# Graph attention layer 0: row weights copied once per group to a PSUM bank, and one bank fewer for turned one-hots

## The chip, the cores and the metric

The kernel runs on one core of a Trainium2 chip as one program. Its time is the device time of one execution in microseconds (us). TensorE (PE in the profile, its weight loads PEld), VectorE (DVE), ScalarE (ACT) and GpSimd (POOL) each work through an instruction list of their own in order, and wait for one another by semaphores. SBUF is the on-chip working memory; PSUM has eight banks, into which TensorE writes its products, and which VectorE and ScalarE can read and write.

## The reference

Four graph layers follow one another, each added to its input and normalised. The change touches layer 0 alone, a graph attention layer on 6250 nodes, 100,000 edges sorted by destination, and 8 heads of 32 features:

```
h = x @ W                                        # 256 features = 8 heads x 32
e = leaky_relu(a_src[src] + a_dst[dst], 0.2)     # one score per edge and head
alpha = exp(e - max over the edges of dst) / (sum over the edges of dst)
out[dst] += h[src] * alpha                       # sum over the edges of dst
x = layernorm(x + relu(out + bias))
```

## The kernel before, in words

Layer 0 works through the edges in 832 steps of 128 edges, 16 steps to a group, so 52 groups. A step belongs to one tile of 128 destination nodes (a "rank"), and there are 49 of these. A step is:

1. GpSimd issues an indirect DMA (line 1031) that gathers the 128 source rows of 256 features and 8 source scores to `rows0`, a ring of 48 steps (three groups). Before a gather that reuses a slot it waits until the product of 48 steps earlier is done.
2. VectorE multiplies the row's 8 heads with the edge's 8 weights, in place (line 1354). The weights have by then replaced the row's 8 scores; they are read with a stride of zero over the 32 features of a head.
3. TensorE multiplies the row block with the step's one-hot matrix (line 1312, "product"), into one of four PSUM banks.
4. VectorE adds the bank to the sums of the rank (line 1337), three steps later in its list than the multiplication of the same step.

The weights of a group come from a "chain" that runs one group ahead, spread over the 16 places k = 0 to 15 of the group before. Its parts stand in the lists between the steps' own instructions: on VectorE in `chain_vector` (first a minimum on the gathered scores, line 1210, which waits for all 16 gathers of the group; at k = 3, 6 and 11 scans that find the running maximum; at k = 13 and 14 the exponent), on ScalarE in `chain_scalar` and on TensorE in `chain_tensor`. ScalarE's last part (k = 14, line 1114) writes exp into the rows; line 1354 waits for it.

The part of the chain that the change touches turns the one-hot matrices. For each quarter c = 0 to 3 of a group ScalarE makes four one-hots (lines 1073 and 1076), TensorE transposes them into a PSUM bank (`turn_hots`, line 1149), ScalarE copies the bank to SBUF (`keep_hot`, line 1085), and TensorE multiplies the copies with the destination scores (`dst_scores`, line 1161). There are two banks, `psum[4]` and `psum[5]`, for even and odd quarters, so that turn c waits for the copy of quarter c - 2. In TensorE's list the turns stand at the end of k = 1, 3, 5 and 6; in ScalarE's list the copies stand at k = 2, 4, 6 and 7, behind whatever ScalarE does at these places (at k = 6 three small copies, lines 1134 to 1136, that wait for VectorE's scans of k = 6). The next product on TensorE stands behind the turn, and the score products of quarters 0, 1, 2 and 3 come at k = 3, 5, 7 and 8.

When a rank ends, its sums are closed over the next eight steps (`close_vector`, lines 943 to 983, and `close_scalar`). All of this is put down by hand in Python loops; no scheduler moves it. Layers 1 and 2 (gathers on line 1416) and layer 3 (gathers on line 1886) follow when the last rank of layer 0 is closed.

Of the kernel before, what the change touches and what calls it, by code (L numbers as in the profile page):

```python
# [9 lines left out]
ALU = mybir.AluOpType  # L10
# [3 lines left out]
P = 128  # L14
NODES = 6250
EDGES = 100000
FEAT = 256
# [8 lines left out]
GROUPS = -(-STEPS // GROUP)  # L26
# [12 lines left out]
ROW0 = FEAT + HEADS0  # L39
# [84 lines left out]
def bcast(ap, axis, shape):  # L124
    return ap.unsqueeze(axis).to_broadcast(shape)
# [134 lines left out]
def build(nc, io):  # L260
    ctx = ExitStack()
    with ctx:
# [3 lines left out]
        def signal(name, by=1):  # L266
            return Signal(ctx.enter_context(nc.semaphore(name)), by)
# [29 lines left out]
        psum = [ctx.enter_context(nc.psum_tensor(f"bank{k}", [P, 512], F32)) for k in range(8)]  # L297
# [47 lines left out]
        s_weighted, s_scaled = signal("rows_weighted"), signal("sums_scaled")  # L345
        s_denscaled = signal("denominators_scaled")
        s_chain = {n: signal(f"{n}_chain") for n in ("vector", "tensor", "scalar")}
        s_far, s_hot4 = signal("distance_made"), signal("four_hots_made")
        s_mixed, s_reverse = signal("message_mixed"), signal("reverse_scaled")
        s_mean, s_bias, s_residual = signal("mean_made"), signal("bias_added"), signal("residual_added")  # L350
# [533 lines left out]
        S, H, D = GROUP, HEADS0, HEAD0_DIM  # L884
        W0_ROW = FEAT + H + 1
        BANKS0, LAG0 = 4, 3
        rows0 = reg_x[:, 0:3 * S * W0_ROW].rearrange("p (s f) -> p s f", f=W0_ROW)
        hots0 = reg_a[:, 0:2 * S * P].rearrange("p (s f) -> p s f", f=P)
        hots_t = reg_a[:, 2 * S * P:2 * S * P + 1024].rearrange("p (s f) -> p s f", s=2)
# [13 lines left out]
        step_masks, tails, states, begins = (cut(2 * P, rows=1) for _ in range(4))  # L903
        assert at_b[0] <= 7488
        level = small[0:1, 400:400 + 4 * H].rearrange("p (k f) -> p k f", k=2)
        bank_t, bank_3, bank_d, bank_c = (psum[4], psum[5]), psum[6][:, 0:3 * P], psum[6][:, 3 * P:4 * P], psum[7]

        h0_a = a_order.named("middle_clear start_clear end_clear")
        h0_v = v_order.named("level begins ones src_less src_below src_at")
        h0_p = p_order.named("src_idx")  # L910
        src_below = reg_w[:, 1280:1280 + POSITIONS]
# [76 lines left out]
        def close_scalar(e, i):  # L988
# [19 lines left out]
        ch_a = s_chain["scalar"].named(  # L1008
            "upright hot0 kept3 hot1 kept_hot0 step_masks hot2 kept_tails kept_hot1 hot3 begins kept_hot2 kept_hot3 "
            "begin_col part shrink weights", GROUPS)  # L1010
        far0 = s_far.take(STEPS_PAD)
        weighted0 = s_weighted.take(STEPS_PAD)
# [3 lines left out]
        def group0(g):  # L1016
            return rows0[:, g % 3 * S:(g % 3 + 1) * S, :], slice(g * S, (g + 1) * S)
# [47 lines left out]
        def chain_scalar(e, g, k, ahead):  # L1065
# [13 lines left out]
            def keep_hot(c):  # L1079
                e.wait_ge(*ch_t.at(f"hots{c}", g))  # L1080
                if c >= 2:
                    e.wait_ge(*ch_t.at(f"dst{c - 2}", g))
                elif g:
                    e.wait_ge(*ch_t.at(f"dst{c + 2}", g - 1))
                e.copy(hots_t[:, c % 2, :], bank_t[c % 2][:, :]).then_inc(*ch_a.done(f"kept_hot{c}"))  # L1085

            if ahead:
                if k == 0:
# [33 lines left out]
            if k == 2:  # L1122
                keep_hot(0)
            if k == 4:
# [3 lines left out]
                                                      h=H)).then_inc(*ch_a.done("kept_tails"))  # L1128
# [12 lines left out]
        def chain_tensor(e, g, k, ahead):  # L1141
            def turn_hots(c):
                e.wait_ge(*ch_a.at(f"hot{c}", g))
                if c >= 2:
                    e.wait_ge(*ch_a.at(f"kept_hot{c - 2}", g))
                elif g:
                    e.wait_ge(*ch_a.at(f"kept_hot{c + 2}", g - 1))
                for n in range(4):
                    t = e.transpose(bank_t[c % 2][:, n * P:(n + 1) * P], hots0[:, (g * S + 4 * c + n) % (2 * S), :],  # L1149
                                    ident[:, :])  # L1150
                t.then_inc(*ch_t.done(f"hots{c}"))

# [12 lines left out]
            if ahead:  # L1165
                if k == 1:
                    e.wait_ge(*ch_a.at("upright", g))
                    e.wait_ge(*ch_v.at("capped", g))
                    for n in range(3):
                        t = e.transpose(bank_3[:, n * P:(n + 1) * P], upright[:, n * P:(n + 1) * P], ident[:, :])  # L1170
# [9 lines left out]
            if k == 1:  # L1180
                turn_hots(0)
# [135 lines left out]
        def heads_vector(e):  # L1317
# [24 lines left out]
                            ALU.mult).then_inc(*h0_v.done("src_below"))  # L1342
            e.wait_ge(*h0_v.at("src_below"))
            e.tensor_tensor(src_at_i, src_at, src_below, ALU.add).then_inc(*h0_v.done("src_at"))
            for k in range(S):
                chain_vector(e, 0, k)
            e.wait_ge(*pre_p.at("rest_clear"))
            e.wait_ge(*h0_a.at("end_clear"))
            for i in range(STEPS_PAD):
                g, k = i // S, i % S  # L1350
                row = rows0[:, i % (3 * S), :]
                v = row[:, 0:FEAT].rearrange("p (h d) -> p h d", h=H)
                e.wait_ge(*ch_a.at("weights", g))
                e.tensor_tensor(v, v, bcast(row[:, FEAT:ROW0], 2, [P, H, D]), ALU.mult).then_inc(*weighted0.up)  # L1354
                if g + 1 < GROUPS:
                    chain_vector(e, g + 1, k)
                if i >= LAG0:
                    add(i - LAG0)
                close_vector(e, i)
            for i in range(STEPS_PAD, STEPS_PAD + LAG0 + 16):  # L1360
                if i < STEPS_PAD + LAG0:
                    add(i - LAG0)
                close_vector(e, i)
# [902 lines left out]
```

## Time and profile before

| | |
|---|---|
| median of 3 runs | 5286.16 us (5281.18 to 5288.01) |
| the profiled execution | 5284.91 us |
| its span, first to last instruction | 5283.1 us |
| granted TensorE clock, mean of the span | 0.824 |
| busy share of the span | PE 74%, DVE 66%, ACT 49%, POOL 73% |
| layer 0's steps (first to last line 1354) | 138.1 to 1206.2 us |

The profile records one execution. A row of a group of instructions gives the engine, the operation, the tiles written and read, the count, the busy time and the mean duration of one. An engine's idle time is put down to what ended it. The chain of waits goes back from the last instruction of a stretch, at each step to what released it. Durations of neighbouring VectorE or ScalarE instructions overlap somewhat at their ends, so start-to-start times are the better measure of what one adds. The granted clock 1.00 is TensorE's upper level (2.4 GHz) and 0.50 the lower (1.2 GHz).

### The profile page before, as it was taken

The page shows a single profiled execution, that of the slowest core. Times are in us where ns is not written, and L with a number is a line of the kernel's source. Part 1 is how long each engine was busy: PE and PEld are TensorE (multiplying, and loading weights), DVE is VectorE, ACT ScalarE, POOL GpSimd, SP SyncE. Part 2 cuts the span into 40 slices and gives each one's busy share as a digit, 9 for nine tenths or more (in the row PEclk, how much of TensorE's full clock was granted, in tenths as well). Part 3 has the DMA queues.
Part 4 walks back from the last instruction along what each step waited for, and adds up shares of the span by engine and source line. Part 5 has one row for each costly group of instructions (what it writes and reads, how often), then busy time and mean ns, then how long its engine had stood idle before and what let it go on. Part 6 is the DMA issues. An engine that isn't in the chain of part 4 may idle for free.

```text
span 5283.1 us, 86663 instructions
## 1 busy us (share of the span) xinstructions
PE 3888.6 (74%) x13357; PEld 2393.2 (45%) x13357; DVE 3504.2 (66%) x10780; ACT 2567.7 (49%) x6941; POOL 3861.1 (73%) x3995
## 2 busy tenths in 40 slices
PE   7888888886777777677777777676777657666663
PEld 5666666663444444344434434343334334444442
DVE  5889888885555455354444445666666578888887
ACT  3667666674555555355555551000000166666665
POOL 3777777766777777677777776777777777777775
PEclk8889889898998999777787787878887777777776
DMA  6444444433333333443333333333333322222222
GB/s 171 117 123 123 123 122 122 124 108 106 110 112 111 112 111 112 127 133 112 113 112 111 112 112 100 109 109 109 109 110 109 97 57 57 57 57 57 57 57 67
DMA packets 252627, 549.14 MB, mean 104 GB/s; under 512 B 71467, under 2 KB 136235, under 8 KB 252108
## 3 DMA queue, kind: packets, MB, share of 16 engines
q0 software_dynamic: 178752, 478.34, 33.3%
q1 hardware_dynamic: 45804, 42.37, 2.6%
q10 hardware_dynamic: 27552, 22.89, 1.5%
q8 instruction: 157, 2.57, 0.2%
q14 instruction: 362, 2.97, 0.2%
HBM read 501.16 MB, written 42.15 MB: 103 GB/s over the span
## 4 chain that ended last, share of the span: by engine, by line
POOL 55%; issue 20%; PE 10%; ACT 6%; DVE 4%; DMA 2%; SPq 1%; DVEq 0%; ACTq 0%; POOLq 0%
POOL scratch L1416 41%; POOL scratch L1886 14%; PE bank L1312 5%; PE bank L1161 3%; ACT scratch L1073 2%; DMA scratch<-tab_x,src_idx 1%; DVE reg_acc L1337 1%; PE bank L1149 1%; ACT scratch L1085 1%; DVE reg_x L1354 1%; SPq L872 1%; ACT scratch L1076 1%; DMA scratch<-tab_h,src_idx 1%; POOL reg_x L1031 0%; ACT scratch L1121 0%
## 5 line engine op out<-in xcount | busy, mean ns | idle before, releaser
L1468 PE MATMUL bank<-scratch 128*128 x4986 | 1904.2, 495 | 761.6 <-SPq L1428 407.3
L1478 DVE TENSOR_TENSOR reg_acc<-reg_acc,bank 128x256 f32 x2493 | 1048.1, 420 | 1361.7 <-PE bank L1468 1298.4
L1416 POOL DMA_INDIRECT scratch<-tab_x,src_idx x1566 | 1491.5, 952 | 533.3 <-issue 469.4
L1468 PEld LDWEIGHTS bank<-scratch 128*128 128x128 f32 x4986 | 964.3, 228 | 1602.9 <-issue 1549.0
L1031 POOL DMA_INDIRECT reg_x<-tab_h,src_idx x832 | 831.6, 1000 | 291.0 <-issue 176.7
L1416 POOL DMA_INDIRECT scratch<-tab_h,src_idx x783 | 744.4, 951 | 260.7 <-issue 234.3
L1886 POOL DMA_INDIRECT scratch<-tab_h,src_idx x783 | 741.2, 947 | 248.6 <-issue 237.7
L1937 PE MATMUL bank<-reg_w,scratch 128*128 128x260 f32 x1664 | 637.5, 527 | 286.6 <-issue 185.2
L1437 ACT ACTIVATE scratch<-iota_row,dst_loc 128x128 f32<-128x128 f32 x1662 | 572.1, 392 | 348.2 <-PE bank L1468 333.9
L1312 PE MATMUL bank<-reg_x,scratch 128*128 128x265 f32 x1664 | 577.8, 458 | 73.3 <-DVE reg_x L1354 71.1
L1937 PEld LDWEIGHTS bank<-reg_w,scratch 128*128 128x128 f32 x1664 | 377.3, 253 | 509.7 <-issue 312.1
L1968 ACT ACTIVATE edge_w<-scratch,attr 128x68 f32 x832 | 288.5, 347 | 311.1 <-SPq L1898 281.9
L1312 PEld LDWEIGHTS bank<-reg_x,scratch 128*128 128x128 f32 x1664 | 302.9, 215 | 203.6 <-DVE reg_x L1354 172.1
L1337 DVE TENSOR_TENSOR reg_acc<-reg_acc,bank 128x265 f32 x832 | 355.3, 427 | 45.8 <-PE bank L1312 35.3
L2054 DVE TENSOR_TENSOR reg_acc<-reg_acc,bank 128x260 f32 x832 | 350.3, 421 | 16.1 <-PE bank L1937 3.6
L1354 DVE TENSOR_TENSOR reg_x<-reg_x 128x256 f32<-128x256 f32 x832 | 344.6, 414 | 0.5 <-ACT reg_x L1114 0.5
L1453 DVE TENSOR_SCALAR scratch<-iota_row,dst_loc,edge_w 128x128 f32<-128x128 f32 x831 | 322.3, 389 | 6.1 <-issue 6.1
L1952 ACT ACTIVATE scratch<-iota_row,dst_loc 128x128 f32<-128x128 f32 x832 | 319.8, 386 | 3.4 <-DMA tab_h<-reg_w 1.6
L1787 ACT ACTIVATE adst<-adst,small 128x1 f32<-128x1 f32 x49 | 14.4, 294 | 611.2 <-DVE adst L1830 611.2
L2037 DVE SCALAR_TENSOR_TENSOR reg_w<-scratch,attr,edge_w 128x68 f32<-128x68 f32 x832 | 237.8, 286 | 95.0 <-ACT edge_w L1968 83.4
L2085 DVE TENSOR_TENSOR reg_w<-reg_w,bank 128x520 f32<-128x520 f32 x416 | 286.2, 688 | 0.5
L1442 ACT ACTIVATE scratch<-scratch 128x512 f32<-128x512 f32 x416 | 261.7, 629 | 13.1
(314 smaller groups left out, 4374.9 us busy)
## 6 DMA issues: line engine op xcount, KB each, us to landing
scratch<-tab_x,src_idx POOLq DMA_INDIRECT x1566, 2.8
scratch<-tab_h,src_idx POOLq DMA_INDIRECT x1566, 2.7
reg_x<-tab_h,src_idx POOLq DMA_INDIRECT x832
tab_h<-scratch ACTq DMA_DIRECT2D x7, 924.0 KB, 6.4
reg_x<-in_x SPq DMA_DIRECT2D x7, 896.0 KB, 11.3
reg_w<-in_x SPq DMA_DIRECT2D x49, 128.0 KB, 2.5
tab_x<-reg_acc SPq DMA_DIRECT2D x49, 128.0 KB
tab_xs<-reg_w SPq DMA_DIRECT2D x49, 128.0 KB, 2.7
```

What stands on the lines that cost most here:

```text
L1031: e.indirect_dma_start(rows0[:, t % (3 * S), 0:ROW0], None, tab_h0, bass.IndirectOffsetOnAxis(ap=src_idx[:, t:t + 1], axis=0)).then_inc(*g ...
L1312: e.matmul(psum[i % BANKS0][:, 0:W0_ROW], hots0[:, i % (2 * S), :], rows0[:, i % (3 * S), :], start=True, stop=True).then_inc(*product0.up)
L1337: e.tensor_tensor(v, v, psum[i % BANKS0][:, 0:W0_ROW], ALU.add).then_inc(*added0.up)
L1354: e.tensor_tensor(v, v, bcast(row[:, FEAT:ROW0], 2, [P, H, D]), ALU.mult).then_inc(*weighted0.up)
L1416: e.indirect_dma_start(ring_rows[:, j % SLOTS, :], None, self.table, bass.IndirectOffsetOnAxis(ap=src_idx[:, j:j + 1], axis=0)).then_inc(* ...
L1437: e.activation(ring_hots[:, i % HOTS, :], iota_row[:, :], ACT.Abs, scale=-1.0, bias=dst_loc[:, i:i + 1]).then_inc(*self.far.up)
L1453: e.tensor_scalar(ring_hots[:, i % HOTS, :], iota_row[:, :], dst_loc[:, i:i + 1], edge_w[:, i:i + 1], ALU.is_equal, ALU.mult).then_inc(*se ...
L1468: e.matmul(self.bank(i), ring_hots[:, i % HOTS, :], rows, start=True, stop=True).then_inc(*self.product.up)
L1478: e.tensor_tensor(v, v, self.bank(i), ALU.add).then_inc(*self.added.up)
L1886: e.indirect_dma_start(ring_rows[:, j % SLOTS, 0:ROW3], None, tab_h3, bass.IndirectOffsetOnAxis(ap=src_idx[:, j:j + 1], axis=0)).then_inc( ...
L1937: e.matmul(psum[i % BANKS][:, 0:WIDE3], hots3[:, i % HOTS, :], scaled3[:, i % 4, :], start=True, stop=True).then_inc(*product3.up)
L2054: e.tensor_tensor(v, v, psum[i % BANKS][:, 0:WIDE3], ALU.add).then_inc(*added3.up)
```

## The change

A new small buffer `weights0` lies in `psum[5]`: two halves of 16 x 8 weights. When the last step of a group stands in VectorE's list, VectorE copies the next group's weights out of the rows into the half that this group uses (`move_weights`, one copy of 128 x 128 elements per group, 52 in all), and line 1354's successor (line 1363) reads the weights from there, waiting for the copy and not for ScalarE. `psum[5]` is thereby taken from the turned one-hots: all four quarters go through `psum[4]`, and turn c waits for the copy of quarter c - 1. Lines below the first edit move by 1 to 11.

```diff
+        weights0 = psum[5][:, 0:2 * S * H].rearrange("p (g s h) -> p g s h", g=2, h=H)
-        bank_t, bank_3, bank_d, bank_c = (psum[4], psum[5]), psum[6][:, 0:3 * P], psum[6][:, 3 * P:4 * P], psum[7]
+        bank_t, bank_3, bank_d, bank_c = psum[4], psum[6][:, 0:3 * P], psum[6][:, 3 * P:4 * P], psum[7]
+        moved0 = s_moved.take(GROUPS)
...
-                e.copy(hots_t[:, c % 2, :], bank_t[c % 2][:, :]).then_inc(*ch_a.done(f"kept_hot{c}"))
+                e.copy(hots_t[:, c % 2, :], bank_t[:, :]).then_inc(*ch_a.done(f"kept_hot{c}"))
...
             def turn_hots(c):
                 e.wait_ge(*ch_a.at(f"hot{c}", g))
-                if c >= 2:
-                    e.wait_ge(*ch_a.at(f"kept_hot{c - 2}", g))
+                if c:
+                    e.wait_ge(*ch_a.at(f"kept_hot{c - 1}", g))
                 elif g:
-                    e.wait_ge(*ch_a.at(f"kept_hot{c + 2}", g - 1))
+                    e.wait_ge(*ch_a.at("kept_hot3", g - 1))
...
+            def move_weights(g):
+                e.wait_ge(*ch_a.at("weights", g))
+                if g >= 2:
+                    e.wait_ge(*weighted0((g - 1) * S - 1))
+                e.tensor_copy(weights0[:, g % 2], group0(g)[0][:, :, FEAT:ROW0]).then_inc(*moved0.up)
...
-                e.wait_ge(*ch_a.at("weights", g))
-                e.tensor_tensor(v, v, bcast(row[:, FEAT:ROW0], 2, [P, H, D]), ALU.mult).then_inc(*weighted0.up)
+                e.wait_ge(*moved0(g))
+                e.tensor_tensor(v, v, bcast(weights0[:, g % 2, k, :], 2, [P, H, D]), ALU.mult).then_inc(*weighted0.up)
...
                 close_vector(e, i)
+                if k == S - 1 and g + 1 < GROUPS:
+                    move_weights(g + 1)
```

On VectorE at the border of two groups (the last product sum of one, the first row multiplication and the chain's first minimum of the next) the list before reads:

```order
L1276 TENSOR_TENSOR scratch<-scratch 128x128 [waits vector_chain]
L877 ISA [waits product_added,edge_product]
L1337 TENSOR_TENSOR reg_acc<-reg_acc,bank 128x265
L1354 TENSOR_TENSOR reg_x<-reg_x 128x256 [waits scalar_chain]
L877 ISA [waits product_added,edge_product]
L1337 TENSOR_TENSOR reg_acc<-reg_acc,bank 128x265
L1354 TENSOR_TENSOR reg_x<-reg_x 128x256 [waits scalar_chain]
L1210 TENSOR_TENSOR scratch<-reg_x,scratch 128x128 [waits group0_gathered]
```

and now, at the same place:

```order
L1279 TENSOR_TENSOR scratch<-scratch 128x128 [waits vector_chain]
L878 ISA [waits product_added,edge_product]
L1340 TENSOR_TENSOR reg_acc<-reg_acc,bank 128x265
L1363 TENSOR_TENSOR reg_x<-reg_x,bank 128x256 [waits weights_moved]
L878 ISA [waits product_added,edge_product]
L1340 TENSOR_TENSOR reg_acc<-reg_acc,bank 128x265
L1352 COPY bank<-reg_x 128x128 [waits rows_weighted,scalar_chain]
L1363 TENSOR_TENSOR reg_x<-reg_x,bank 128x256 [waits weights_moved]
L1213 TENSOR_TENSOR scratch<-reg_x,scratch 128x128 [waits group0_gathered]
```

One copy per group has come in, ahead of the group's first multiplication, which waits for it, and the multiplication has a bank as its second input.

On TensorE the order stays, and only the bank of the odd quarters changes. From the second turn (k = 3) on the list before reads:

```order
L1149 MATMUL bank5<-ident,scratch 128x128 [waits scalar_chain]
L1149 MATMUL bank5<-ident,scratch 128x128 x3
L840 TENSOR_LOAD step_rows
L877 ISA [waits scalar_chain]
L1161 MATMUL bank6<-adst,scratch 128x8
```

and the fourth turn with what stands behind it (k = 6 and 7):

```order
L1149 MATMUL bank5<-ident,scratch 128x128 [waits scalar_chain]
L1149 MATMUL bank5<-ident,scratch 128x128 x3
L1312 MATMUL bank3<-reg_x,scratch 128x265 [waits product_added,rows_weighted]
L1194 MATMUL bank7<-ident,scratch 128x1 [waits vector_order,scalar_chain]
```

Now the fourth turn goes to the bank of the other three:

```order
L1152 MATMUL bank4<-ident,scratch 128x128 [waits scalar_chain]
L1152 MATMUL bank4<-ident,scratch 128x128 x3
L1315 MATMUL bank3<-reg_x,scratch 128x265 [waits product_added,rows_weighted]
L1197 MATMUL bank7<-ident,scratch 128x1 [waits vector_order,scalar_chain]
```

The wait has the same semaphore, but a later value: the copy of the quarter just before, where it was the copy of two quarters before. On ScalarE the copies stand where they stood:

```order
L1134 COPY scratch<-scratch 1x120 [waits vector_chain]
L1135 COPY scratch<-scratch 1x120
L1136 COPY scratch<-small 1x8
L1085 COPY scratch<-bank4 128x512 [waits tensor_chain]
L1085 COPY scratch<-bank5 128x512 [waits tensor_chain]
L1102 COPY scratch<-bank7 128x2 [waits tensor_chain]
```

These are the third and the fourth quarter's copies of the list before; now both read bank 4, and the fourth turn stands between them in time.

## Rows read from the trace of the kernel before

**Rows 1.** Chain of waits from 117 to 1176 us, shares of the stretch by line.

```profile
by line: PE bank L1312 23.4%; PE bank L1161 15.1%; ACT scratch L1073 10.3%; issue 10.0%; PE bank L1149 4.5%; ACT scratch L1085 4.3%; DVE reg_acc L1337 4.0%; DVE reg_x L1354 3.5%; ACT scratch L1076 2.5%; POOL reg_x L1031 1.9%; ACT scratch L1
```

**Rows 2.** Line 1031: duration min/median/max in ns, starts; who waited for it (us, times).

```profile
L1031 POOL DMA_INDIRECT reg_x<-tab_h,src_idx x832: 942/947/2046, 84.7 to 1168.3; - x167
  DVE scratch L1210: 13.0, 7
```

**Rows 3.** The page's costliest groups: gathers of layer 0 and of layer 3.

```profile
L1031 POOL DMA_INDIRECT reg_x<-tab_h,src_idx x832 | 831.6, 1000 | 291.0 <-issue 176.7 <-PE bank L1312 76.5 <-DMA tab_h<-scratch 37.8
L1886 POOL DMA_INDIRECT scratch<-tab_h,src_idx x783 | 741.2, 947 | 248.6 <-issue 237.7 <-DMA tab_h<-reg_w 10.2 <-SPq L1896 0.6
```

**Rows 4.** Timeline, POOL and DVE: start, duration (us), what [idle before <- releaser].

```profile
603.79 0.94 POOL L1031 DMA_INDIRECT reg_x<-tab_h,src_idx  x1 [0.30 <-PE bank L1312]
603.85 0.43 DVE L1337 TENSOR_TENSOR reg_acc<-reg_acc,bank 128x265 f32 x1 [0.56 <-PE bank L1312]
...
612.55 0.42 DVE L1354 TENSOR_TENSOR reg_x<-reg_x 128x256 f32<-128x256 f32 x1
612.74 1.04 POOL L1031 DMA_INDIRECT reg_x<-tab_h,src_idx  x1 [0.30 <-issue]
```

**Rows 5.** Line 1210, the chain's first VectorE instruction in each group.

```profile
L1210 DVE TENSOR_TENSOR scratch<-reg_x,scratch x52: 278/285/334, 117.2 to 1175.4; 128x128 f32<-128x128 f32 x52
```

**Rows 6.** Windows: length, busy time (count) by engine, granted clock, DMA share, GB/s.

```profile
611.33:630.33 19.00, 15.81 (x91) 11.48 (x90) 17.65 (x64) 12.24 (x33) 14.64 (x15) 1.00 0.38 102
630.33:642.20 11.87, 8.49 (x52) 6.17 (x52) 9.59 (x36) 11.54 (x31) 9.13 (x10) 1.00 0.46 123
642.20:652.40 10.20, 10.06 (x35) 8.12 (x34) 5.95 (x21) 4.01 (x10) 7.76 (x9) 0.50 0.58 160
674.11:698.67 24.56, 21.19 (x91) 16.01 (x90) 18.15 (x67) 16.92 (x43) 18.94 (x19) 0.72 0.49 132
```

**Rows 7.** Line 1337's waits for the product, whole span: us, times.

```profile
  PE bank L1312: 35.3, 45
```

**Rows 8.** Timeline of ScalarE and TensorE around the second and fourth turn.

```profile
614.77 0.57 ACT L1085 COPY scratch<-bank 128x512 f32<-128x512 f32 x1
614.91 0.66 PE L1149 MATMUL bank<-ident,scratch 128*128 128x128 f32 x4 [0.50 <-ACT scratch L1076]
...
620.36 0.66 PE L1149 MATMUL bank<-ident,scratch 128*128 128x128 f32 x4
620.85 0.61 PE L1312 MATMUL bank<-reg_x,scratch 128*128 128x265 f32 x2
620.90 0.57 ACT L1085 COPY scratch<-bank 128x512 f32<-128x512 f32 x1
622.53 0.43 DVE L1337 TENSOR_TENSOR reg_acc<-reg_acc,bank 128x265 f32 x1
```

**Rows 9.** Timeline of the next group, at the lower clock from 642.2 us.

```profile
641.75 0.69 PE L1149 MATMUL bank<-ident,scratch 128*128 128x128 f32 x4 [1.12 <-ACT scratch L1076]
643.31 1.05 ACT L1085 COPY scratch<-bank 128x512 f32<-128x512 f32 x2
649.91 0.43 DVE L1337 TENSOR_TENSOR reg_acc<-reg_acc,bank 128x265 f32 x1 [1.49 <-PE bank L1312]
```

**Rows 10.** Lines by shape, VectorE: count, busy us, mean ns, idle before.

```profile
L1478 DVE TENSOR_TENSOR reg_acc<-reg_acc,bank 128x256 f32 x2493 | 1048.1, 420 | 1361.7 <-PE bank L1468 1298.4 <-DVE reg_acc L1478 47.5 <-issue 1.8
L2029 DVE COPY bank<-edge_w 128x64 f32<-128x64 f32 x52 | 11.6, 223 | 0.9 <-ACT edge_w L1946 0.3
```

**Rows 11.** Timeline of VectorE and ScalarE at the border of two groups.

```profile
629.04 0.32 ACT L1114 ACTIVATE reg_x<-scratch 128x128 f32<-128x128 f32 x1 [3.85 <-DVE scratch L1276]
630.00 0.43 DVE L1354 TENSOR_TENSOR reg_x<-reg_x 128x256 f32<-128x256 f32 x1
630.33 0.29 DVE L1210 TENSOR_TENSOR scratch<-reg_x,scratch 128x128 f32<-128x128 f32 x1
630.53 0.43 DVE L1337 TENSOR_TENSOR reg_acc<-reg_acc,bank 128x265 f32 x1
```

More of the change, by code:

```diff
@@ L347, in build @@
         s_chain = {n: signal(f"{n}_chain") for n in ("vector", "tensor", "scalar")}
+        s_moved = signal("weights_moved")
         s_far, s_hot4 = signal("distance_made"), signal("four_hots_made")
@@ L1143, in turn_hots @@
                 e.wait_ge(*ch_a.at(f"hot{c}", g))
-                if c >= 2:
-                    e.wait_ge(*ch_a.at(f"kept_hot{c - 2}", g))
+                if c:
+                    e.wait_ge(*ch_a.at(f"kept_hot{c - 1}", g))
                 elif g:
-                    e.wait_ge(*ch_a.at(f"kept_hot{c + 2}", g - 1))
+                    e.wait_ge(*ch_a.at("kept_hot3", g - 1))
                 for n in range(4):
-                    t = e.transpose(bank_t[c % 2][:, n * P:(n + 1) * P], hots0[:, (g * S + 4 * c + n) % (2 * S), :],
+                    t = e.transpose(bank_t[:, n * P:(n + 1) * P], hots0[:, (g * S + 4 * c + n) % (2 * S), :],
                                     ident[:, :])
@@ L1344, in heads_vector @@
             e.tensor_tensor(src_at_i, src_at, src_below, ALU.add).then_inc(*h0_v.done("src_at"))
+            def move_weights(g):
[3 more added lines that the diff above has]
+                e.tensor_copy(weights0[:, g % 2], group0(g)[0][:, :, FEAT:ROW0]).then_inc(*moved0.up)
             for k in range(S):
                 chain_vector(e, 0, k)
+            move_weights(0)
             e.wait_ge(*pre_p.at("rest_clear"))
@@ L1350, in heads_vector @@
                 g, k = i // S, i % S
-                row = rows0[:, i % (3 * S), :]
-                v = row[:, 0:FEAT].rearrange("p (h d) -> p h d", h=H)
-                e.wait_ge(*ch_a.at("weights", g))
-                e.tensor_tensor(v, v, bcast(row[:, FEAT:ROW0], 2, [P, H, D]), ALU.mult).then_inc(*weighted0.up)
+                v = rows0[:, i % (3 * S), 0:FEAT].rearrange("p (h d) -> p h d", h=H)
+                e.wait_ge(*moved0(g))
+                e.tensor_tensor(v, v, bcast(weights0[:, g % 2, k, :], 2, [P, H, D]), ALU.mult).then_inc(*weighted0.up)
                 if g + 1 < GROUPS:
```

## The prediction

> **What bounds the kernel now.** I read the chain of waits of layer 0 first, then the gathers, then single groups in the timeline. The page's first lines mislead here: GpSimd is busy 73% of the span, so the gathers look like the bound. The chain of layer 0's stretch says otherwise: the products hold 23.4% of it, the score products 15.1%, ScalarE's one-hots 10.3%, the turns 4.5% and their copies 4.3%, while the gathers have 1.9% [rows 1]. The reader is to see that the two steps the change delays already stand in this chain.
>
> The gathers run without a pause. From the first to the last issue are 1168.3 - 84.7 = 1083.6 us [rows 2] for 831 steps, 1.304 us each: 1.000 us busy and the rest an issue gap of 0.30 us [rows 3, 4]. A group of 16 gathers is thus 20.9 us. The other loop, of VectorE, TensorE and ScalarE, takes from the first to the last start of line 1210 1175.4 - 117.2 = 1058.2 us for 51 groups [rows 5], 20.75 us each. Of this VectorE waited for gathers only 13.0 us, at 7 groups [rows 2]. Without them the loop would take (1058.2 - 13.0) / 51 = 20.5 us. So the two are nearly equal, and in 44 groups of 51 it was not the gathers but the loop that set the time.
>
> The loop has two forms. At the full granted clock a group takes 19.0 us, and VectorE is busy for 17.65 of them; where the clock drops for some time, it takes 24.6 us (674 to 699) or 11.87 + 10.20 + 2.87 = 24.9 us (630 to 655), with VectorE waiting [rows 6]. In the second form TensorE sets the time: VectorE's add waits 1.49 us for a product [rows 9].
>
> **The change part by part.**
>
> *Row multiplication from PSUM, 832 times.* For VectorE I take no cost: 256 elements with a bank as one input take 420 ns [rows 10], and with both in SBUF 0.42 us [rows 4]. Bounds: -0.03 to +0.03 us per step, -25 to +25 us. The Trainium skill ("VectorE: DVE Perf Modes", the section on the TRN2 errata) counts 120 cycles of fixed cost with PSUM as the source, against 58 from SBUF, at 0.96 GHz. By that each step would be 62 / 0.96 = 65 ns longer, an estimate from that page, and VectorE 54 us longer; the rows just named don't show it for two-input instructions.
>
> *What it does for the gathers.* A gather that starts under line 1354 (both inputs in SBUF) takes 1.04 us, one that starts with a product sum (one input a bank) 0.94 [rows 4]. In layer 3, where the weighting instruction reads a bank, the same gather has a mean of 947 ns against 1000 here [rows 3]. At most 832 x 0.053 = 44 us go from GpSimd's time; this relief I expect to be real. But the loop behind the gathers gains from it only the 13.0 us that VectorE waited for them. **Term 1: -13 us.** Bounds 0 and -44.
>
> *The copy, 52 times.* 64 elements to a bank take 223 ns [rows 10]. A VectorE instruction of 128 elements from SBUF, line 1210, lasts 0.29 us, and its successor starts 0.20 us after it [rows 11]. The group's first multiplication waits for the copy's end, so up to 0.34 us, with 0.05 us for the hand-over, an estimate. The weights are there when the copy comes to its turn: line 1114 ends at 629.36, and the first multiplication stood at 630.00 [rows 11], so no new wait for ScalarE. Behind the copy are the next group's multiplications and line 1210, on which TensorE's first turn of the chain waits. In groups where VectorE has time left later some of it vanishes; I take 0.25 us. **Term 2: 51 x 0.25 = +13 us.** Bounds 0 and 51 x 0.34 = 17 us.
>
> *One bank for the turns.* The second turn started at 614.91; it now waits for the first copy, which ended at 614.77 + 0.57 = 615.34 [rows 8]: 0.43 us later. VectorE does not feel it by itself; TensorE's score products behind it waited for other things too. The fourth turn started at 620.36, as soon as its one-hots were made, and the third copy ended at 620.90 + 0.57 = 621.47: 1.11 us. The reason is the order on ScalarE: three small copies and the third copy stand between these one-hots and the release. Everything on TensorE behind the turn shifts by that: products, the begins, the score products of the last two quarters. In the next group the fourth turn stood at 641.75 and the third copy ended at 643.31 + 0.57 = 643.88 [rows 9], 2.13 us.
>
> How much reaches VectorE depends on how early the product is. In the group at 611 us the product ready at 620.85 + 0.61 = 621.46 was added at 622.53 [rows 8], 1.07 us of room, so that almost all of 1.11 us is hidden. In the group at 630 us there is none, since the add waited for TensorE anyway [rows 9], and all 1.1 to 2.1 us count. VectorE waited for the product 45 times in 51 groups [rows 7], about once a group, so most groups have little room somewhere behind the turn. Between 0.05 and 1.6 us I take two thirds of the usual 1.11, 0.75 us. **Term 3: 51 x 0.75 = +38 us.** Bounds 51 x 0.05 = 3 and 51 x 1.6 = 82 us.
>
> *The clock.* In the group at 630 us TensorE waited 1.12 us ahead of the fourth turn [rows 9], and right then the granted clock fell from 1.00 to 0.50 for 10 us [rows 6]. The change puts another wait at that very turn. A group of the second form costs about 24.9 - 19.0 = 5.9 us more. How many groups change form can't be read from here; between -4 and +15 groups I take 2. **Term 4: +12 us.** Bounds -24 and +88.
>
> The sum: 5284.9 (the profiled execution) - 13 + 13 + 38 + 12 = 5334.9; the profiled execution lies 1.3 us below the median, so I forecast 5336 us. The layers behind start with the end of this loop and are not touched, so the whole delay stays.
>
> **The rivals.**
>
> *A: the gathers were the bound after all, and the relief is the result.* For it: GpSimd never rests, and seven groups started on a landing. Then TensorE's new wait must be hidden wholly, as in the group at 611 us. Time: 5286 - 13 = 5273, and 5286 - 44 = 5242 if every step were gather-bound. Against: 1.9% of the chain. It decides if the loop grows by less than 13 / 51 = 0.25 us per group less 0.2% of the time (10.6 us), so under 0.05 us per group. The Trainium skill speaks for the relief itself ("SBUF — State Buffer", "Who interferes with whom"): a VectorE instruction with two SBUF inputs contends with a GpSimd instruction that reads SBUF. The trace agrees [rows 3, 4]; whether the program gets faster by it is what the rows on the loop deny.
>
> *B: a wash.* The waits hide up to 0.05 to 0.45 us per group: -13 + 51 x 0.05 to -13 + 51 x 0.45, so 5276 to 5297.
>
> *C: the clock multiplies the loss.* TensorE's new waits bring eight to fifteen more groups to the second form: 5336 + 6 x 5.9 to 5336 + 13 x 5.9, 5371 to 5413. For it: the drop behind a wait of 1.12 us. Against: an equal wait of 0.50 us at 614.4 to 614.9 was followed by no drop [rows 6, 8].
>
> *D: VectorE pays for reading PSUM.* With the 65 ns above the loop gets 54 us longer, 5390.
>
> **How the numbers follow.** Forecast (loop longer, 5297 to 5371) 0.55; A 0.13; B 0.14; C 0.15; D 0.03. What a measurement of this kernel can tell from no change is about 0.2%, 10.6 us, so 5276 and 5297 part the cases: faster 0.13, same 0.14, slower 0.55 + 0.15 + 0.03 = 0.73. The range has to reach A's likelier end, 5273, below, and the nearer half of C, 5390, above; about 0.08 lies beyond each end. The forecast's own range is 5297 to 5371.
>
> **What would show it.** Right: gathers with a mean near 960 ns and GpSimd waiting for products, which it never does now; a gap of about 1 us ahead of the fourth turn, ended by ScalarE's copy; VectorE's waits for the product (35.3 us now) more than doubled; line 1210 never waiting for a landing; first to last line 1210 near 1058 + 50 us. Wrong: if the gap is there and the waits for the product don't grow, term 3 was hidden and B holds; if the gathers stay at 1000 ns, the contention isn't line 1354's; if first to last line 1210 falls below 1045 us, A holds.

## The result, and the profile after

The changed kernel takes 5411.74 us (median of 4 runs, 5396.1 to 5420.66) where the kernel before takes 5287.09 on the same chip (4 runs): the ratio is 1.0233, with a 95% interval of 1.0206 to 1.026. Slower was forecast, but by 49 us; it is 125 us slower, and outside the range. The profiled execution took 5408.52 us, with a span of 5406.7 us.

The length of layer 0's loop comes first. Line 1210 is now line 1213 (as in [rows 5]: duration min/median/max in ns, then first and last start).

```profile
L1213 DVE TENSOR_TENSOR scratch<-reg_x,scratch x52: 282/284/355, 116.4 to 1289.1; 128x128 f32<-128x128 f32 x52
```

The loop grew from 1058.2 us [rows 5] to 1289.1 - 116.4 = 1172.7, by 114.5 us of the 124.7. The last group, behind the loop, holds another 6: the last weighting instruction starts 1325.7 - 1289.1 = 36.6 us after the last line 1213, and before it was 1206.2 - 1175.4 = 30.8. The next two fences give its rows, line 1354 of before and line 1363 of after.

```profile
L1354 DVE TENSOR_TENSOR reg_x<-reg_x x832: 369/418/491, 138.1 to 1206.2; 128x256 f32<-128x256 f32 x167
```

```profile
L1363 DVE TENSOR_TENSOR reg_x<-reg_x,bank x832: 359/412/422, 139.4 to 1325.7; 128x256 f32<-128x256 f32 x167
```

The multiplication from the bank costs VectorE nothing, as term by term the prediction had it: 412 ns in the median, against 418. The copy (line 1352) is 283 ns long and waits for nothing but 0.4 us once:

```profile
L1352 DVE COPY bank<-reg_x x52: 266/283/295, 139.0 to 1312.7; 128x128 f32<-128x128 f32 x52
```

The page's group of the gathers, which answers to [rows 3], shows the relief and what came of it:

```profile
L1034 POOL DMA_INDIRECT reg_x<-tab_h,src_idx x832 | 799.3, 961 | 426.3 <-PE bank L1315 230.7
```

A gather takes 961 ns instead of 1000, so GpSimd is 831.6 - 799.3 = 32 us less busy. But it now waits for products, because the slots of the rows come free later. The 230.7 us are not all waiting, since a gap of 0.30 us lies between any two gathers, whatever it is put down to. In the kernel before all 831 gaps are 0.30 to 0.31 us long, the 76.5 us that [rows 3] puts down to products among them, so GpSimd waited for no product there. Now 147 gaps are longer than 0.35 us, by 136 us in all above 0.30. No VectorE instruction waits for a landing any more. GpSimd has left the chain of waits (117 to 1300 us, shares by line; [rows 1] before):

```profile
by line: PE bank L1315 26.1%; PE bank L1164 18.2%; issue 10.0%; PE bank L1152 8.6%; ACT scratch L1076 6.9%; ACT scratch L1088 3.8%; DVE reg_acc L1340 3.6%; DVE reg_x L1363 3.6%; ACT scratch L1124 1.7%; ACT L995 1.4%; PE bank L1199 1.3%; PE 
```

The products rose from 23.4 to 26.1%, the score products from 15.1 to 18.2%, the turns (line 1152) from 4.5 to 8.6%: all TensorE. Its own list of waits in that stretch (what waited <- for what: us, times, longest) has at its head

```profile
PE bank L1152 <- ACT scratch L1088: 82.1, 76, 3.1
PE bank L1315 <- DVE reg_x L1363: 75.9, 160, 2.6
```

and in the kernel before, in its stretch (117 to 1176 us), it had

```profile
PE bank L1312 <- DVE reg_x L1354: 68.2, 131, 2.3
PE bank L1149 <- ACT scratch L1076: 33.7, 42, 2.3
```

The turns waited for one-hots (line 1076) 33.7 us in all; now they wait for the copies out of the bank (line 1088) 82.1 us, 1.08 us each time. Turn by turn these are 46.5 us at 43 groups for the second, 4.0 us at 5 for the third and 31.6 us at 28 for the fourth. VectorE's wait for the product, 35.3 us before [rows 7], is 102.9 on the page:

```profile
L1340 DVE TENSOR_TENSOR reg_acc<-reg_acc,bank 128x265 f32 x832 | 354.0, 425 | 114.0 <-PE bank L1315 102.9
```

That is 68 us of more waiting in a loop that is 114 longer. Another 30 us come at VectorE's instruction at k = 6 that waits for the tails (the last values of each step's scan at k = 3, which TensorE turns at k = 4, behind the second turn, and ScalarE copies). This is its wait before and after:

```profile
DVE scratch L1225 <- ACT scratch L1126: 59.4, 38, 5.3
```

```profile
DVE scratch L1228 <- ACT scratch L1129: 89.8, 50, 5.9
```

VectorE is also busy 20 us longer, the 52 copies included. Why TensorE is late by so much shows in the windows (columns as [rows 6]), first the whole loop of before, then of after with three of its groups:

```profile
117.17:1175.43 1058.26, 898.69 (x4558) 665.61 (x4558) 892.48 (x3202) 732.56 (x1952) 807.23 (x809) 0.88 0.45 122
```

```profile
116.41:1289.13 1172.72, 965.95 (x4558) 722.52 (x4558) 912.54 (x3254) 734.53 (x1952) 775.27 (x809) 0.83 0.40 110
614.57:634.60 20.03, 16.91 (x90) 12.82 (x90) 17.91 (x65) 14.97 (x39) 15.18 (x16) 0.91 0.40 109
660.70:681.64 20.94, 17.12 (x90) 12.60 (x90) 18.21 (x66) 12.23 (x32) 15.49 (x17) 0.92 0.39 105
681.64:710.01 28.37, 21.98 (x90) 16.68 (x90) 18.56 (x69) 17.06 (x47) 15.55 (x17) 0.76 0.38 106
```

TensorE runs the same 4558 matmuls and is busy 966 us for them instead of 899. Its granted clock is 0.83 instead of 0.88. With two levels, 2.4 and 1.2 GHz, a mean clock c over a length L means 2 x (1 - c) x L at the lower one. By that estimate the loop spent 254 us at 1.2 GHz before and 399 now; the clock records in the two traces, which hold no level but these two, give 246 and 399. Of the loop's 51 groups 13 ran at 1.00 from end to end before and 3 do now: the quick groups too spend part of their time at the lower clock (0.91, 0.92). Groups of 24 us or more were 9 before and are 18 now.

The slow group shows how the wait and the clock belong together. Here are 1.5 us windows of it:

```profile
683.14:684.64 1.50, 0.81 (x7) 0.59 (x6) 1.10 (x5) 1.47 (x5) 1.20 (x2) 1.00 0.50 130
684.64:686.14 1.50, 0.97 (x5) 0.49 (x3) 1.35 (x7) 1.47 (x6) 1.20 (x2) 1.00 0.40 127
686.14:687.64 1.50, 0.63 (x4) 0.42 (x4) 1.50 (x7) 1.50 (x6) 1.08 (x2) 1.00 0.37 101
...
689.14:690.64 1.50, 1.50 (x7) 1.21 (x7) 0.23 (x2) 0.63 (x2) 0.89 (x1) 0.52 0.36 93
690.64:692.14 1.50, 1.50 (x6) 1.18 (x5) 1.47 (x6) 1.47 (x5) 0.94 (x1) 0.50 0.32 90
...
693.64:695.14 1.50, 0.36 (x2) 0.00 (x0) 1.06 (x4) 1.47 (x5) 0.87 (x1) 1.00 0.79 247
695.14:696.64 1.50, 0.59 (x3) 0.62 (x4) 0.00 (x0) 0.77 (x3) 0.08 (x1) 0.79 0.50 123
696.64:698.14 1.50, 1.50 (x7) 0.82 (x6) 0.00 (x0) 0.58 (x1) 0.00 (x0) 0.50 0.71 246
```

And the timeline of the turns and of the copies they wait for (start, duration, what, idle before):

```profile
686.11 0.57 ACT L1088 COPY scratch<-bank 128x512 f32<-128x512 f32 x1
686.82 0.63 PE L1152 MATMUL bank<-ident,scratch 128*128 128x128 f32 x4 [1.21 <-ACT scratch L1088]
...
695.34 0.57 ACT L1088 COPY scratch<-bank 128x512 f32<-128x512 f32 x1
696.05 1.09 PE L1152 MATMUL bank<-ident,scratch 128*128 128x128 f32 x4 [2.05 <-ACT scratch L1088]
698.18 0.43 DVE L1340 TENSOR_TENSOR reg_acc<-reg_acc,bank 128x265 f32 x1 [3.19 <-PE bank L1315]
```

The second turn waits 1.21 us for the first copy. TensorE has been busy 0.6 to 1.0 us out of 1.5 up to there, and after that the clock falls to 0.50, although TensorE is busy without a pause from 689 on. The fourth turn waits 2.05 us for the third copy, and the clock, just back at 1.00, falls again. The same four transposes take 1.09 us instead of 0.63, VectorE then waits 3.19 us for a product, and the group takes 28.37 us.

### The profile page after: what moved, and what is told of

The parts are those of the page before. It is cut to its first block, busy times and chain, and to the rows that moved or that the text cites. A ratio compares the mean times of both kernels' runs of the same rounds, so it can differ in the third digit from the quotient of the medians.

```text
span 5406.7 us, 86766 instructions
## 1 busy us (share of the span) xinstructions
PE 3954.0 (73%) x13357; PEld 2440.3 (45%) x13357; DVE 3520.5 (65%) x10832; ACT 2571.3 (48%) x6941; POOL 3830.8 (71%) x3995
## 4 chain that ended last, share of the span: by engine, by line
POOL 53%; issue 20%; PE 14%; ACT 5%; DVE 4%; DMA 1%; SPq 1%; DVEq 0%; ACTq 0%; POOLq 0%
POOL scratch L1427 40%; POOL scratch L1897 13%; PE bank L1315 6%; PE bank L1164 4%; PE bank L1152 2%; ACT scratch L1076 2%; DVE reg_acc L1340 1%; ACT scratch L1088 1%; DVE reg_x L1363 1%; DMA scratch<-tab_x,src_idx 1%; DMA scratch<-tab_h,src_idx 1%; SPq L873 1%; PE bank L1479 0%; ACT scratch L1124 0%; DVE reg_acc L2141 0%
## 5 line engine op out<-in xcount | busy, mean ns | idle before, releaser
L1034 POOL DMA_INDIRECT reg_x<-tab_h,src_idx x832 | 799.3, 961 | 426.3 <-PE bank L1315 230.7
L1315 PE MATMUL bank<-reg_x,scratch 128*128 128x265 f32 x1664 | 611.9, 481 | 80.2 <-DVE reg_x L1363 78.8
L1340 DVE TENSOR_TENSOR reg_acc<-reg_acc,bank 128x265 f32 x832 | 354.0, 425 | 114.0 <-PE bank L1315 102.9
L1315 PEld LDWEIGHTS bank<-reg_x,scratch 128*128 128x128 f32 x1664 | 323.6, 228 | 212.0 <-DVE reg_x L1363 172.7
L1363 DVE TENSOR_TENSOR reg_x<-reg_x,bank 128x256 f32<-128x256 f32 x832 | 339.1, 408 | 1.9
L1164 PE MATMUL bank<-adst,scratch 128*128 x1664 | 258.1, 282 | 39.8 <-issue 37.5
L1164 PEld LDWEIGHTS bank<-adst,scratch 128*128 128x128 f32 x1664 | 259.6, 234 | 59.7 <-issue 52.3
```

Source lines behind the costliest of these rows:

```text
L1034: e.indirect_dma_start(rows0[:, t % (3 * S), 0:ROW0], None, tab_h0, bass.IndirectOffsetOnAxis(ap=src_idx[:, t:t + 1], axis=0)).then_inc(*g ...
L1164: m = e.matmul(bank_d[:, t % S * H:(t % S + 1) * H], hots_t[:, c % 2, n * P:(n + 1) * P], adst[:, bass.DynSlice(rank_value(e, "tensor", t) ...
L1315: e.matmul(psum[i % BANKS0][:, 0:W0_ROW], hots0[:, i % (2 * S), :], rows0[:, i % (3 * S), :], start=True, stop=True).then_inc(*product0.up)
L1340: e.tensor_tensor(v, v, psum[i % BANKS0][:, 0:W0_ROW], ALU.add).then_inc(*added0.up)
L1363: e.tensor_tensor(v, v, bcast(weights0[:, g % 2, k, :], 2, [P, H, D]), ALU.mult).then_inc(*weighted0.up)
```

## The experiments

Theory T: the turns' new waits cost the time, directly and through the lower clock that follows them. Rival V: the copy and the reads from PSUM cost it. Rival W: TensorE has no time to spare, and whatever is added to it costs time. Rival O, in e5 and e8: the lateness of the fourth quarter costs it, wait or not. Each row below is one kernel: its median, the ratio to the kernel before on the same chip with its 95% interval, the loop (first to last start of what was line 1210), the granted clock in it, and the time at 1.2 GHz by the estimate above (a clock of two digits leaves it some 12 us either way). The first row is the kernel before as it ran beside e1 to e4, with the loop and the clock of the trace that the rows ahead of the prediction come from. Loop and clock are those of one execution, which can lie off the median: 39 us below it in e8, 15 above in e11, 11 below in e12.

```
                                  median   ratio [95% interval]     loop    clock  at 1.2 GHz
before                            5283.22  1                        1058.3  0.88   254
after                             5411.74  1.0233 [1.0206, 1.0260]  1172.7  0.83   399
e1_one_bank                       5421.56  1.0250 [1.0230, 1.0269]  1200.2  0.80   480
e2_turn4                          5400.09  1.0218 [1.0201, 1.0235]  1180.8  0.80   472
e3_one_bank_filled                5348.49  1.0118 [1.0101, 1.0135]  1127.1  0.87   293
e4_two_banks_filled               5281.37  0.9993 [0.9983, 1.0002]  1051.2  0.91   189
e5_turns_behind_scores            5363.20  1.0144 [1.0128, 1.0161]  1134.1  0.83   386
e6_two_banks_behind_scores        5344.47  1.0131 [1.0115, 1.0146]  1105.5  0.86   310
e7_behind_scores_filled           5385.27  1.0201 [1.0187, 1.0215]  1151.3  0.86   322
e8_fourth_turn_later              5468.34  1.0353 [1.0327, 1.0379]  1194.3  0.80   478
e9_fourth_later_filled            5418.75  1.0264 [1.0242, 1.0286]  1180.4  0.82   425
e10_three_product_banks           5338.75  1.0109 [1.0094, 1.0123]  1102.6  0.87   287
e11_weights_and_two_banks         5291.11  1.0024 [1.0012, 1.0035]  1077.0  0.87   280
e12_two_banks_relieved_filled     5282.65  1.0003 [0.9994, 1.0012]  1041.9  0.92   167
```

**The one bank alone.** The kernel before, with one bank for the turns and nothing else of the change:

```diff
-        bank_t, bank_3, bank_d, bank_c = (psum[4], psum[5]), psum[6][:, 0:3 * P], psum[6][:, 3 * P:4 * P], psum[7]
+        bank_t, bank_3, bank_d, bank_c = psum[4], psum[6][:, 0:3 * P], psum[6][:, 3 * P:4 * P], psum[7]
...
-                if c >= 2:
-                    e.wait_ge(*ch_a.at(f"kept_hot{c - 2}", g))
+                if c:
+                    e.wait_ge(*ch_a.at(f"kept_hot{c - 1}", g))
...
```

> The kernel before with one bank for all four turns and nothing else: weights stay in the rows, no copy. Theory T (the new waits ahead of the turns make the loss, 0.9 us per group by themselves and the rest by the lower clock that follows them): 5380 to 5415 us, about 1.7 us per group idle ahead of the turns and about 400 us of layer 0 at the lower clock, as in the changed kernel. Rival V (the copy and the reads of PSUM on VectorE make it): 5285 to 5310 us.

It costs 138 us, as much as the whole change or a little more, and 7 us above the range. Its turns wait for the copies as after's do (the list of waits from 117 to 1300 us):

```profile
PE bank L1149 <- ACT scratch L1085: 88.0, 80, 3.1
```

So V is refuted: without a copy and without a multiplication from PSUM the loss is all there.

**The fourth turn alone.** Both banks stay; only the fourth turn waits for the third copy, as if it had one bank:

```diff
-                    e.wait_ge(*ch_a.at(f"kept_hot{c - 2}", g))
+                    e.wait_ge(*ch_a.at(f"kept_hot{c - 1 if c == 3 else c - 2}", g))
```

> The kernel before with two banks, but the fourth turn alone waits for the third copy (a wait added, nothing else). Theory T: the fourth turn's 1.1 us is the larger part of the waits, so 5340 to 5390 us. If the second turn's 0.43 us at k = 3, where the new clock drops begin, is what matters, under 5320 us. Rival V: no change, 5287 us.

One wait per group, 56.8 us in all, costs 117 us, 10 us above the range:

```profile
PE bank L1149 <- ACT scratch L1085: 56.8, 39, 3.4
```

The second turn's wait adds only 21 us to it in e1_one_bank. It shows at the wait for the tails, which is 57.4 us here, as short as before, and 87.4 in e1. More is lost than is waited, so the waits alone don't explain the loss. A kernel before in which the second turn alone waits was not run.

**One bank, the wait filled.** e1_one_bank with two identity transposes into a free bank ahead of the second turn's wait and six ahead of the fourth's. Nobody reads them:

```diff
+                for n in range((0, 2, 0, 6)[c]):
+                    e.transpose(psum[5][:, 0:P], ident[:, :], ident[:, :])
...
```

> As e1_one_bank, and ahead of the wait of the second and the fourth turn TensorE makes 2 and 6 transposes of the identity into the free bank 5 that nobody reads. Theory T: TensorE does not idle there, the granted clock falls no more often than before (about 250 us of layer 0 instead of 400), and though TensorE does more work the time falls to 5320 to 5360 us. Rival W (the waits cost by delay alone and the clock is a side effect): no gain, 5385 us or more, as in e1_one_bank or slower by the filling.

TensorE gets 408 matmuls more, the turns still cannot start before the copies, and the program is 73 us shorter than e1_one_bank. The loop's windows, first of e1_one_bank, then of this one:

```profile
117.30:1317.50 1200.20, 1005.35 (x4558) 753.86 (x4558) 903.73 (x3202) 735.26 (x1952) 795.66 (x809) 0.80 0.40 107
```

```profile
117.50:1244.60 1127.10, 974.82 (x4966) 726.66 (x4966) 899.66 (x3202) 734.96 (x1952) 795.56 (x810) 0.87 0.42 114
```

More work, and less busy time: 975 us for 4966 against 1005 for 4558. This parts the loss of the one bank in two. About 73 us of 138 are the lower clock; the other 65 us, at a clock near that of before (0.87 and 0.88), are the waits themselves with what the filling costs. W is refuted here.

**Two banks, filled.** The kernel before, with two such transposes, into the turn's own bank, ahead of the waits for the one-hots of the second to fourth quarter:

```diff
-                e.wait_ge(*ch_a.at(f"hot{c}", g))
...
+                for n in range((0, 2, 2, 2)[c]):
+                    e.transpose(bank_t[c % 2][:, n * P:(n + 1) * P], ident[:, :], ident[:, :])
+                e.wait_ge(*ch_a.at(f"hot{c}", g))
```

> The kernel before with two banks, and ahead of the wait for the one-hots of the second, third and fourth turn TensorE makes 2 transposes of the identity into the bank that the turn overwrites. Theory T: less idle time, so less time at the lower clock than the 246 us of before, against 0.3 us more work per turn where TensorE is late: 5260 to 5290 us. Rival W: the filling only delays, 5290 to 5330 us.

The clock rises to 0.91, and the time stays within the interval of no change. VectorE's waits show a part of why: line 1210 (here 1212) waits for gathers 29.5 us at 19 groups, where it was 13.0 at 7 [rows 2].

```profile
DVE scratch L1212 <- DMA reg_x<-tab_h,src_idx: 29.5, 19, 2.9
```

The loop has run up against the gathers, which follow each other without a pause here too, at 20.8 us a group; this is rival A's limit, reached from the other side. e12, below, takes that limit away.

**The turns moved behind the score products.** The order on TensorE is changed, so that a turn stands behind the score products of the quarter before and its copy has time: in the changed kernel (e5), in the kernel before (e6), and in the changed kernel with filling (e7, with e4's lines):

```diff
-            "turned3 hots0 hots1 dst0 tails hots2 dst1 hots3 begins dst2 dst3 larger", GROUPS)
+            "turned3 hots0 dst0 hots1 tails dst1 hots2 begins dst2 hots3 dst3 larger", GROUPS)
...
             if k == 3:
+                dst_scores(0)
                 turn_hots(1)
-                dst_scores(0)
...
```

> The changed kernel (one bank, weights copied to PSUM), with each turn moved in TensorE's list behind the score products of the quarter before, which wait for that quarter's copy anyway; the fourth turn so stands at k = 7, not 6. Theory T: the new wait has nothing left to cost, the clock recovers (at most 250 us of layer 0 at the lower level), the gathers' relief can show: 5245 to 5290 us. Rival V (copy and PSUM reads cost something of their own): 5300 us or more with no wait left ahead of the turns. Rival O (the later fourth turn delays the chain as much as the wait did): 5350 us or more.

> The kernel before (two banks, weights in the rows) with the same move of the turns alone. Theory T: the loop is no slower than before, and the gathers at 1.30 us each hold it: 5265 to 5295 us, with more waits of line 1210 for landings than 13 us. The difference to e5_turns_behind_scores is then what the copy and the relief of the gathers make together: 0 to -30 us.

> As e5_turns_behind_scores, and 2 transposes of the identity into the turns' bank ahead of the wait for the one-hots of the second, third and fourth quarter. Theory T: still less time at the lower clock (under 200 us of layer 0) and the gathers, relieved, no longer hold the loop: 5230 to 5275 us. Rival W: only delay, slower than e5_turns_behind_scores by 10 us or more.

The turns' wait has gone, but the score products wait 56.1 us for the copies in its place, and VectorE waits for what comes of the begins (the running maxima that a step's second scan starts from, turned on TensorE at k = 7) behind the later turn. These are rows of e5_turns_behind_scores, of TensorE and of VectorE:

```profile
PE bank L1164 <- ACT scratch L1088: 56.1, 48, 2.6
DVE scratch L1243 <- ACT scratch L1105: 83.4, 46, 6.4
```

The same move makes the kernel before 1.3% slower (e6), where there is no wait to win. So my expectation of a recovery was wrong: the move has its own price, some 62 us, as rival O had it, and e5 only trades one wait for another. On top of it the filling costs 22 us (e7), though the clock rises: here W holds. Ahead of the second to fourth turn of e5 the trace has no wait of TensorE that the filling could lie in.

**Only the fourth turn later** (e8, in the changed kernel, the fourth copy behind that of the begins on ScalarE), and this with filling (e9):

```diff
-            "turned3 hots0 hots1 dst0 tails hots2 dst1 hots3 begins dst2 dst3 larger", GROUPS)
+            "turned3 hots0 hots1 dst0 tails hots2 dst1 begins dst2 hots3 dst3 larger", GROUPS)
...
-            if k == 6:
-                turn_hots(3)
...
                 dst_scores(2)
+                turn_hots(3)
...
```

> The changed kernel with the fourth turn alone moved, to k = 7 behind the score products of the third quarter (which wait for the third copy anyway), and on ScalarE the fourth copy behind the copy of the begins. Turns 1 to 3 stand as in the changed kernel. Theory T: the fourth turn's wait is gone without delaying the begins, so layer 0 is at the lower clock for at most 280 us: 5270 to 5320 us. Rival O (the fourth quarter's own lateness is what costs, wait or not): 5345 us or more, as with all turns moved.

> As e8_fourth_turn_later, and 2 transposes of the identity into the turns' bank ahead of the wait for the one-hots of the second, third and fourth quarter. Theory T: less time at the lower clock, and the gathers at about 1.26 us each leave room that the kernel with two banks and the same filling did not have (there the gathers held it at 5281 us): 5250 to 5300 us. Rival W: only delay, 10 us or more slower than e8_fourth_turn_later.

Both missed. e8 waits less ahead of its turns than after does (52.8 us to 82.1), yet it is 1.2% slower by the ratios, with some 478 us at 1.2 GHz. What is left is the second turn's wait, 49.5 of the 52.8 us, which is as long as in after (46.5). Its row:

```profile
PE bank L1152 <- ACT scratch L1088: 52.8, 50, 2.5
```

The filling gives back 50 us, and the profiled execution has less time at 1.2 GHz, so the clock has a part in it. But here the filling stands behind the wait for the copy, not ahead of it, and this wait stays (47.3 us, 50 times); why it gains is not shown. The sum of the turns' waits does not tell how much time is spent at the lower clock.

**Two banks again, three for products.** The changed kernel with two banks for the turns and the weights in the fourth product bank:

```diff
-        BANKS0, LAG0 = 4, 3
-        weights0 = psum[5][:, 0:2 * S * H].rearrange("p (g s h) -> p g s h", g=2, h=H)
+        BANKS0, LAG0 = 3, 2
+        weights0 = psum[3][:, 0:2 * S * H].rearrange("p (g s h) -> p g s h", g=2, h=H)
...
```

> The changed kernel with two banks for the turns again, and the weights in the fourth product bank: three product banks, product sums two steps behind instead of three. Theory T: no new wait ahead of the turns; the copy costs 0.2 us per group, the relief gives up to 13 us, and a shorter lag takes one step of room from the products at k = 7 to 9, 0.5 to 1 us per group: 5290 to 5330 us, and under 320 us at the lower clock. Rival V (copy and PSUM reads on VectorE make the loss): 5380 us or more.

This wins back half of the loss (1.0109 against 1.0233) and is 9 us above the range. VectorE waits 90.5 us for products, where e11, with four product banks, waits 43.4, so the rest is probably paid there:

```profile
DVE reg_acc L1340 <- PE bank L1315: 90.5, 96, 2.9
```

So the fourth product bank was probably not to be had for nothing either.

**The weights in PSUM with both banks.** Everything of the change but the one bank. The room is made by packing other small parts together (the turned mask parts into the second turn bank, the begins into the first, the tails beside the score products), and the third copy stands ahead of three small ones on ScalarE:

```diff
-        weights0 = psum[5][:, 0:2 * S * H].rearrange("p (g s h) -> p g s h", g=2, h=H)
...
-        bank_t, bank_3, bank_d, bank_c = psum[4], psum[6][:, 0:3 * P], psum[6][:, 3 * P:4 * P], psum[7]
+        weights0 = psum[7][:, 0:2 * S * H].rearrange("p (g s h) -> p g s h", g=2, h=H)
...
+        bank_t, bank_3, bank_d = (psum[4], psum[5]), psum[5][:, 0:3 * P], psum[6][:, 3 * P:4 * P]
+        bank_tails, bank_b, bank_l = psum[6], psum[4], psum[5][:, 3 * P:4 * P]
...
```

> The changed kernel (four product banks, weights copied to PSUM) with both turn banks back: the chain's other parts are packed into three banks (the first turn of a group's masks and scores, and the larger scores, into bank 5; the begins into bank 4; the tails beside the score products in bank 6), which leaves bank 7 for the weights. On ScalarE the third copy stands ahead of the three small copies. Theory T: no turn waits for the copy just before, so at most 280 us of layer 0 at the lower clock, the copy costs 0.2 us per group, and line 1210 no longer waits for landings: 5270 to 5305 us. Rival V: what VectorE does for the copy and the bank reads costs more than that, 5330 us or more.

The copy, the reads from the bank, the relief of the gathers and the packing together cost 12 us (6 to 18 by the interval); the one bank, and what the order on ScalarE gives, make the rest, 1.0233 less 1.0024 or some 110 us. The gathers have the short form here too:

```profile
L1035 POOL DMA_INDIRECT reg_x<-tab_h,src_idx x832 | 801.3, 963 | 327.8 <-issue 170.3
```

**The same, filled** (e11 with e4's lines):

> As e11_weights_and_two_banks, and 2 transposes of the identity into the turn's bank ahead of the wait for the one-hots of the second, third and fourth quarter. The kernel before with this filling had a loop of 20.0 us per group and stood at the gathers' 20.9 us (5281 us). Theory T: with the gathers at 20.2 us per group the loop's gain shows: 5240 to 5275 us, faster than both kernels. If the copy and the later begins eat it, 5275 to 5300 us.

```profile
117.40:1159.30 1041.90, 889.37 (x4864) 678.18 (x4864) 903.06 (x3254) 732.68 (x1953) 778.54 (x810) 0.92 0.45 124
```

The shortest loop of all, 1041.9 us, with 0.92, and no wait of VectorE for a landing. Yet in the whole time it is equal to the kernel before (0.9994 to 1.0012) and to e4_two_banks_filled within what can be told; the 5240 to 5275 us of theory T were missed, and the gathers' limit was not all that kept e4 from a gain. No version beat the kernel before by more than the measurement can tell.

## Why the prediction was wrong in size

*What bounds the kernel: right.* The loop of VectorE, TensorE and ScalarE set the time and not the gathers, so their relief was lost (136 us of GpSimd's waiting for products, where there was none). The gathers stood close behind, as said (e4).

*Row multiplication from PSUM at no cost: right.* 412 ns in the median against 418; line 1363 waited in no group. Rival D falls with it: the longer fixed cost that the Trainium skill counts for PSUM as the source ("VectorE: DVE Perf Modes", TRN2 errata) isn't seen here for an instruction of two inputs. Its 54 us are excluded by e11, which reads the bank in all 832 steps and costs 12 in all.

*Term 1, -13 us: its signs came true, its worth is not shown.* No wait for a landing is left, and the gather came to 961 ns, where 960 was named. But no wait for a landing is left in e1 either, which has no relief: the longer loop alone does away with it. The sign told nothing of the cause.

*Term 2, +13 us: right in size.* The copy is 0.283 us long, 52 x 0.283 = 14.7 us, within its bounds of 0 to 17. Terms 1 and 2 make 0, and e11 measured +12 for both with the packing.

*Term 3, +38 us (bounds 3 to 82): right in kind and within its bounds in size, but the second turn's part was put at nothing.* At a clock near that of before, e3 puts the new waits at no more than 65 us, with the filling's own cost in it. The fourth turn waited as said, 1.13 us each time, but at 28 groups; at the others TensorE came to it when the copy was done. e2 shows that this wait by itself costs most of the loss. The second turn's wait is the longer sum, 46.5 us, and "VectorE does not feel it by itself" was wrong: the tails stand behind that turn, and VectorE's wait for them grew from 59.4 to 89.8 us. e1 less e2 puts it at 21 us.

*Term 4, +12 us for the clock: this step failed.* "Between -4 and +15 groups I take 2" was a guess beside a row that told more. Groups of 24 us or more rose from 9 to 18, by nine and not by two. From 254 to 399 us at 1.2 GHz are 145 us. A slow group of before had 24.56 us at 0.72 [rows 6], so 13.8 us at the lower clock, and was 24.56 - 19.00 = 5.56 us longer: 0.40 us for each. That makes 145 x 0.40 = 59 us, an estimate, as of ten slow groups. e1 less e3 gives nearly the same price, 73 us for 480 - 293 = 187 us at 1.2 GHz, 0.39 us for each. A straight line through all 51 groups gives 0.34 in before and 0.42 in after, so the 59 can be 49 to 61. With 59 in place of 12 the sum is -13 + 13 + 38 + 59 = +97 for the loop, where 114.5 were measured; the remaining 17 are within term 3's bounds.

I had the sign of it in hand: a wait of 1.12 us ahead of this very turn, and the clock at 0.50 behind it [rows 6, 9]. Against it I set one wait of 0.50 us that was followed by no drop. A wait that is half as long was no evidence for one of 1.1 us. The case that came true is rival C, with its 8 to 15 groups and 5371 to 5413 us, to which I gave 0.15. The upper bound of the range, 5390, lay within C.

Open: what makes a wait bring a drop. In after 38 of 54 drops begin between two and five tenths of their group, where the second and the fourth turn wait; in before 15 of 39 do, and they are spread over the whole group. So the new drops lie at the new waits. But e2, with one wait a group, has as much time at 1.2 GHz as e1 with two, and e8, with less waiting than after, has more. The place of a wait in the group seems to count beside its length; no run here isolates it.

## What to carry to other kernels

When a change adds a wait to TensorE, look in the trace of before at what the granted clock did behind waits of that length, price a slow group from the same trace, and give the number of new slow groups a range that reaches up, not a guess near zero: here nine of 51 groups more were slow, not two and not all. Follow each new wait through everything that stands behind it in the engine's list, as the tails behind the second turn. A bank taken from a two-bank rotation puts the reader's copy in series with the next writer; an engine's relief is worth only what another waited for it. Where a wait cannot be avoided, throwaway matmuls ahead of it may cost less than the idle time, as long as the gap is there to hold them: they won 73 us in e3 and cost 22 in e7.

## What was not expected of the hardware

Work that nobody reads made the program shorter: 408 transposes more in e1's loop, 1005 to 975 us of TensorE's busy time, 0.80 to 0.87 in the granted clock, 73 us off the time. And a gather on GpSimd got 4% shorter (1000 to 961 ns), for the most part because a VectorE instruction beside it took one of its two inputs from PSUM instead of SBUF. Some of it is the slower loop: in e1, which is as slow and takes both from SBUF, the gather takes 986 ns; in e11, which is nearly as quick as before and reads the bank, 963.

```profile
L1031 POOL DMA_INDIRECT reg_x<-tab_h,src_idx x832 | 820.2, 986 | 434.2 <-PE bank L1312 235.8
```
